# First cross-attention in two slots a batch, on pairs of 64-row score tiles

**Trace summary.** How to read it: one execution, slowest core, us unless ns; L and a number is a source line. 1 busy time by engine, 2 the same in 40 slices (tenths; PEclk the granted TensorE clock), 3 DMA queues, 4 the chain that set the end, 5 groups by cost and what they waited for, 6 DMA issues and landing times.

```text
span 1081.2 us, 28451 instructions
## 1 busy us (share of the span) xinstructions
PE 992.3 (92%) x10050; PEld 843.9 (78%) x10050; DVE 641.1 (59%) x1682; ACT 574.9 (53%) x2310; POOL 322.9 (30%) x231
## 2 busy tenths in 40 slices
PE   4999999987888898799999998899999997977998
PEld 3888888865666666599899998788888886756997
DVE  4677777776688886655611122566666665665443
ACT  2655666542777776444444443566655554543443
POOL 1323322236677784300000000232222335102232
PEclk9999999999899998599999999999999998959999
DMA  6222222232200000000000000000000001000000
GB/s 221 78 77 71 64 78 78 78 125 119 79 1 0 0 0 1 1 1 1 1 2 1 1 1 1 1 2 0 0 0 0 0 1 67 1 0 1 10 10 20
DMA packets 40031, 32.16 MB, mean 30 GB/s; under 512 B 34450, under 2 KB 35748, under 8 KB 39332
## 3 DMA queue, kind: packets, MB, share of 16 engines
q1 hardware_dynamic: 39364, 27.49, 8.0%
q0 software_dynamic: 608, 3.88, 1.0%
HBM read 21.92 MB, written 9.44 MB: 29 GB/s over the span
## 4 chain that ended last, share of the span: by engine, by line
PE 76%; DVE 10%; ACT 6%; issue 5%; POOL 1%; DMA 1%; DVEq 0%; ACTq 0%; SPq 0%; POOLq 0%
PE PJ L1398 11%; PE S L392 6%; PE PJ L372 6%; PE MX L435 5%; PE TP L404 4%; PE PJ L378 3%; PE OV L426 3%; PE OV L423 3%; ACT arena L499 3%; PE S L80 3%; PE OV L1633 3%; PE S L82 3%; PE S L81 3%; PE TP L80 2%; PE PJ L80 2%
## 5 line engine op out<-in xcount | busy, mean ns | idle before, releaser
L499 ACT ACTIVATE arena<-S,small 128x128 f32<-128x128 f32 x512 | 181.4, 380 | 84.7 <-DVE small L585 84.7
L694 POOL TENSOR_TENSOR arena<-arena,small 128x512 f32<-128x512 f32 x128 | 133.3, 1042 | 309.5 <-DVE small L591 309.5
L585 DVE TENSOR_REDUCE small<-S 128x4 f32<-128x512 f32 x128 | 82.5, 686 | 84.5 <-PE S L392 84.5
L1398 PEld LDWEIGHTS PJ<-W,arena 128*128 128x128 f32 x1024 | 122.7, 192 | 4.9 <-ACT arena L1465 0.2
L1398 PE MATMUL PJ<-W,arena 128*128 128x128 f32 x1024 | 123.1, 275 | 0.0
L499 ACT ACTIVATION_READ_ACCUMULATOR arena<-S,small 128x1 f32 x512 | 112.2, 219 | 0.0
L232 POOL TENSOR_TENSOR rstd<-st,consts 128x12 f32<-128x12 f32 (+1 forms) x12 | 19.8, 1651 | 300.5 <-DVE st L224 300.5
L862 ACT ACTIVATE arena<-S,small 128x120 f32<-128x120 f32 x256 | 89.8, 378 | 34.0 <-DVE small L935 34.0
L1465 ACT ACTIVATE arena<-S,b1T 128x512 f32<-128x512 f32 x64 | 43.9, 690 | 92.6 <-PE S L82 92.3
L1496 DVE SCALAR_TENSOR_TENSOR X<-PJ,arena,X 128x128 f32 (+1 forms) x96 | 27.0, 344 | 111.1 <-PE PJ L1398 111.1
L597 DVE COPY arena<-TP 128x512 f32<-128x512 f32 x128 | 86.9, 679 | 0.2 <-PE TP L404 0.2
(11 more groups left out here) (278 smaller groups left out, 2244.9 us busy)
## 6 DMA issues: line engine op xcount, KB each, us to landing
v_scratch<-arena SPq DMA_DIRECT2D x16, 512.0 KB, 2.6
arena<-v_scratch SPq DMA_DIRECT2D x16, 512.0 KB, 4.1
W<-in_W SPq DMA_DIRECT2D x2, 2048.0 KB, 10.2
wqkv<-in_wqkv POOLq DMA_DIRECT2D x1, 1536.0 KB, 6.9
W<-in_w13T POOLq DMA_DIRECT2D x1, 1152.0 KB, 5.3
X<-in_x SPq DMA_DIRECT2D x1, 1024.0 KB, 5.1
out<-X SPq DMA_DIRECT2D x4, 256.0 KB, 2.2
ctxT<-in_ctxT SPq DMA_DIRECT2D x1, 960.0 KB, 10.4
```

Source lines behind the costliest of these rows:

```text
L499: ins = act.activation(t.P[u][:, j * 128:(j + 1) * 128], m.S[u % 2][:, j * 128:(j + 1) * 128], ACT.Exp, bias=t.negmax[u][:, j:j + 1], accu ...
L585: v.tensor_reduce(t.negmax[u], m.S[u % 2][:, :].rearrange("p (j k) -> p j k", j=HU), AX.X, ALU.max, negate=True).then_inc(s["negmax_ready" ...
L694: po.tensor_tensor(P, P, t.inverse[u].unsqueeze(2).to_broadcast([128, HU, 128]), ALU.mult)\
L1398: ins = pe.matmul(m.PJ[e % 2][:, i * D:(i + 1) * D], H[:, c * GT + i * T:c * GT + (i + 1) * T], m.w["W2"][:, (e * C0 + c) * D:(e * C0 + c ...
```

**Timings so far.**

| what | value |
|---|---|
| time, median of 3 runs | 1083.77 us (1081.38 to 1083.96) |
| profiled execution: own time / span | 1083.1 us / 1081.2 us |
| busy over the span: TensorE, VectorE, ScalarE, GpSimd | 992.3, 641.1, 574.9, 322.9 us |
| window 250 to 270 us: TensorE, VectorE, ScalarE, GpSimd busy; granted clock | 14.73, 13.44, 2.70, 16.30 us of 20; 0.99 |
| window 270 to 290 us: the same | 17.19, 12.27, 14.02, 9.71 us of 20; 0.75 |
| window 310 to 330 us: the same | 17.73, 17.05, 15.59, 15.43 us of 20; 1.00 |

**Reference program.**

```python
q = split_heads(queries @ Wq + bq)
k = split_heads(keys @ Wk + bk)
v = split_heads(values @ Wv + bv)
scores = jnp.einsum('bhqd,bhkd->bhqk', q, k) / jnp.sqrt(jnp.float32(HD))
scores = jnp.where(mask, jnp.float32(-1000000000000000.0), scores)
attn = jax.nn.softmax(scores, axis=-1)
ctx = jnp.einsum('bhqk,bhkd->bhqd', attn, v)
ctx = ctx.transpose(0, 2, 1, 3).reshape(b, sq, d)
return ctx @ Wo + bo
```

**Modification.** The heads are dealt to four tiles (quads) of 4 heads. Two tiles make a pair: one uses rows 0 to 63 of the array, the other rows 64 to 127, so that key blocks need 8 head positions where they had 16. A batch has two slots with a pair each, over four score banks. Probabilities are transposed by a plain product with the identity. GpSimd takes over the spread of the reciprocals, the placing of the values and the high part of the W1 split from ScalarE. The tokens and queries of the first two batches are made among the last work of the self-attention. The normalisation, in all stages, becomes a scalar_tensor_tensor with a broadcast reciprocal deviation. In the self-attention one projection moves ahead of the value products.

```diff
-    return v.tensor_scalar(dst, m.X[:, bass.ds(b * D, D)], m.mean[:, bass.ds(b, 1)], m.rstd[:, bass.ds(b, 1)],
-                           ALU.subtract, ALU.mult)
+    return v.scalar_tensor_tensor(dst, m.X[:, bass.ds(b * D, D)], m.mean[:, bass.ds(b, 1)],
+                                  m.rstd[:, bass.ds(b, 1)].to_broadcast([128, D]), ALU.subtract, ALU.mult)
...
+        if not known_last(b):
+            project(b + 1, 1 - p, "q", 1)
         if not known_first(b):
             values(b - 1, 1 - p, 1)
         if not known_last(b):
-            project(b + 1, 1 - p, "q", 1)
...
     if layer == 0:
+        cross0_tokens_tensor(pe, m, 0, 0)
+        cross0_tokens_tensor(pe, m, 1, 1)
         context_values_tensor(pe, m, range(4, 6))
...
     if layer == 0:
+        cross0_project_tensor(pe, m, 0, 0)
+        cross0_project_tensor(pe, m, 1, 1)
         context_values_tensor(pe, m, range(6, B // 2))
...
+        cross0_xT_scalar(act, m, 0, 0)
+        cross0_xT_scalar(act, m, 1, 1)
+        loaded(act, m, "x0")
+        cross0_q_scalar(act, m, 0, 0)
+        cross0_q_scalar(act, m, 1, 1)
...
+        loaded(v, m, "x0")
+        scale_bias(v, m, "x0bq", XHD)
+        cross0_tokens_vector(v, m, 0, 0)
+        cross0_tokens_vector(v, m, 1, 1)
...
+        cross0_q_vector(v, m, 0, 0)
+        cross0_q_vector(v, m, 1, 1)
...
+    t.S = [m.S[0], m.S[1], m.PJ[0], m.PJ[1]]
...
-    def scores(b, p, u):
-        n = U * b + u
-        if u == 0:
+    def scores(b, p, v):
+
+        if v == 0:
             pe.wait_ge(s["q_ready"], b + 1)
             pe.wait_ge(s["kblk_ready"], b + 1)
-        need(pe, s["exp_done"], n - 1)
-        mask = m.maskb[:, bass.ds(b * KL, KL)].unsqueeze(1).to_broadcast([128, HU, KL])
-        pe.matmul(m.S[u % 2][:, 0:HU * KL].rearrange("p (j k) -> p j k", j=HU), m.identb[:, :], mask,
-                  start=True, stop=False)
-        cols = slice(HU * KL * u, HU * KL * (u + 1))
-        split_product(pe, m.S[u % 2][:, 0:HU * KL], t.qT[p], (t.Kblk[p][0][:, cols], t.Kblk[p][1][:, cols]),
-                      start=False).then_inc(s["scores_ready"], 1)
-
-    def transpose_probs(n, u):
-        pe.wait_ge(s["exp_done"], n + 1)
-        need(pe, s["probsT_ready"], n - 1)
-        for j in range(HU):
-            ins = pe.transpose(m.TP[u % 2][0:KL, j * 128:(j + 1) * 128], t.P[u][:, j * KL:(j + 1) * KL], m.ident)
-        ins.then_inc(s["probsT_in_psum"], 1)
-
-    def values(b, p, u):
-        n = U * b + u
-        pe.wait_ge(s["probsT_ready"], n + 1)
-        if u == 0:
+        need(pe, s["exp_done"], QUAD * b + 2 * v - 2)
+        mask = m.maskb[:, bass.ds(b * KL, KL)].unsqueeze(1).to_broadcast([128, QUAD, KL])
+        for g in (2 * v, 2 * v + 1):
+            pe.matmul(t.S[g][:, 0:QK].rearrange("p (j k) -> p j k", j=QUAD), m.identb[:, :], mask, start=True, stop=False)
+        for i, (query, key) in enumerate(((1, 0), (0, 1), (0, 0))):
+            for g in (2 * v, 2 * v + 1):
+                rows, cols = slice(64 * (g % 2), 64 * (g % 2) + 64), slice(QK * v, QK * (v + 1))
+                ins = pe.matmul(t.S[g][:, 0:QK], t.qT[p][query][rows, :], t.Kblk[p][key][rows, cols],
+                                start=False, stop=(i == 2))
+                if i == 2:
+                    ins.then_inc(s["scores_ready"], 1)
+
+    def transpose_probs(b, v):
+        for g in (2 * v, 2 * v + 1):
+            n = QUAD * b + g
+            pe.wait_ge(s["exp_done"], n + 1)
+            need(pe, s["probsT_ready"], n - 1)
+            for j in range(QUAD):
+                ins = pe.matmul(m.TP[g % 2][0:KL, j * 128:(j + 1) * 128], t.P[g][:, j * KL:(j + 1) * KL], m.ident,
+                                start=True, stop=True)
+            ins.then_inc(s["probsT_in_psum"], 1)
...
+        scores(b, p, 0)
+        if not (isinstance(b, int) and b + 2 >= B):
+            cross0_tokens_tensor(pe, m, b + 2, p)
+        if not known_first(b):
+            transpose_probs(b - 1, 1)
+        if not (isinstance(b, int) and b < 2):
+            output(b - 2)
+        if not known_first(b):
+            values(b - 1, 1 - p, 0)
+        scores(b, p, 1)
+        if not known_first(b):
+            transpose_inverse(b - 1)
+        transpose_probs(b, 0)
+        if not (isinstance(b, int) and b + 2 >= B):
+            cross0_project_tensor(pe, m, b + 2, p)
+        if not known_first(b):
+            values(b - 1, 1 - p, 1)
...
+        if not (isinstance(b, int) and b + 2 >= B):
+            cross0_tokens_vector(v, m, b + 2, p)
+        if not (isinstance(b, int) and b < 2):
+            divide(b - 2)
+        maxima(b, 0)
+        maxima(b, 1)
+        if not known_first(b):
+            take_probsT(b - 1, 2)
+            take_probsT(b - 1, 3)
+            inverses(b - 1, 1 - p)
+        if not (isinstance(b, int) and b < 2):
+            take_output(b - 2)
+        maxima(b, 2)
+        maxima(b, 3)
+        take_probsT(b, 0)
+        take_probsT(b, 1)
+        if known_last(b):
+            moments_vector(v, m, 2, 0)
+        if not (isinstance(b, int) and b + 2 >= B):
+            cross0_q_vector(v, m, b + 2, p)
...
-            ins = po.tensor_tensor(part.rearrange("p (h k) -> p h k", h=H),
-                                   keys[:, bass.ds(b * KL, KL)].unsqueeze(1).to_broadcast([128, H, KL]),
-                                   m.headmask.unsqueeze(2).to_broadcast([128, H, KL]), ALU.mult)
+            ins = po.tensor_tensor(part.rearrange("p (j k) -> p j k", j=2 * QUAD),
+                                   keys[:, bass.ds(b * KL, KL)].unsqueeze(1).to_broadcast([128, 2 * QUAD, KL]),
+                                   m.halfmask.unsqueeze(2).to_broadcast([128, 2 * QUAD, KL]), ALU.mult)
...
+    def spread_inverse(b):
+        po.wait_ge(s["inv_done"], b + 1)
+        need(po, s["invT_in_psum"], b)
+        po.tensor_copy(t.spread.rearrange("p (j g d) -> p g j d", j=QUAD, g=QUAD),
+                       t.inverse.rearrange("p (g j) -> p g j", g=QUAD).unsqueeze(3).to_broadcast([128, QUAD, QUAD, XHD]))\
+            .then_inc(s["inv_ready"], 1)
+
+    def place_values(b, p):
+        need(po, s["av_done"], 2 * (b - 1))
+        for g in range(QUAD):
+            own = t.Vblk[p].rearrange("k (g j c) -> k g j c", g=QUAD, j=QUAD)[:, g, :, XHD * g:XHD * (g + 1)]
+            heads = m.V01[0:KL, bass.ds(b * 2 * D + 32 * QUADS[g], 32)].rearrange("k (j c) -> k j c", j=QUAD)
+            ins = po.tensor_copy(own, heads)
+        ins.then_inc(s["vblk_ready"], 1)
+
+    def w1_split(b):
+        piece = w1_piece(b)
+        split_high(po, m, m.w["W1"][:, piece], m.W1hi[:, piece])
+        po.wait_ge(m.split_hi, W1_SPLIT + b + 1)
+        split_low(po, m, m.w["W1"][:, piece], m.W1hi[:, piece], m.W1lo[:, piece])
+
+    def slots(b, p):
+        place_values(b, p)
+        if not known_first(b):
+            if not known_last(b):
+                po.wait_ge(s["scores_ready"], QUAD * b)
+                block(b + 1, 1 - p)
+            spread_inverse(b - 1)
+        w1_split(b)
 
...
-    po.wait_ge(m.att[0]["scores_ready"], U * B)
...
-    po.wait_ge(m.stream_ready, 2)
-    po.memset(m.arena[:, 11520:12544], 0.0).then_inc(m.zeroed, 1)
+    po.wait_ge(m.att[0]["av_done"], GROUPS * B - 1)
+    po.memset(m.arena[:, 10752:11776], 0.0).then_inc(m.zeroed, 1)
...
-    for_batches(po, blocks)
-    po.wait_ge(m.split_hi, W1_SPLIT + B)
-    w1_low(B - 2)
-    w1_low(B - 1)
+    po.wait_ge(m.v01_taken, B // 2)
+    for b in range(B):
+        slots(b, b % 2)
+    spread_inverse(B - 1)
```

More of the change, by code:

```diff
@@ L566, in att_scalar @@
     for_batches(act, slots)
+    if layer == 0:
+        cross0_xT_scalar(act, m, 0, 0)
[3 more added lines that the diff above has]
+        cross0_q_scalar(act, m, 1, 1)
 def att_vector(v, m, layer):
@@ L731 @@
            "inv_done", "inv_ready", "invT_in_psum", "invT_ready", "oT_ready", "out_done", "res_done"]
+QUAD = 4
+QK = QUAD * KL
+QUADS = [0, 2, 1, 3]
 def cr_tiles(m):
@@ L736, in cr_tiles @@
     ar = m.arena
-    t.Kblk = [(m.Kblk_parts[:, H * KL * p:H * KL * (p + 1)], m.Kblk_parts[:, H * KL * (2 + p):H * KL * (3 + p)])
+    t.P = [ar[:, 512 * g:512 * g + QK] for g in range(QUAD)]
+    t.PT = [ar[:, 2048 + 512 * g:2560 + 512 * g] for g in range(QUAD)]
+    t.Kblk = [(m.Kblk_parts[:, 4 * QK * p:4 * QK * p + 2 * QK], m.Kblk_parts[:, 4 * QK * p + 2 * QK:4 * QK * (p + 1)])
               for p in range(2)]
-    t.P = [ar[:, 7680 + 512 * u:7680 + 512 * u + HU * KL] for u in range(U)]
-    t.PT = [ar[:, 9728:10240], ar[:, 10240:10752]]
@@ L741, in cr_tiles @@
     t.qT = [(m.q_parts[:, i * T:(i + 1) * T], m.q_parts[:, (2 + i) * T:(3 + i) * T]) for i in range(2)]
-    t.invT, t.oT = ar[:, 11264:11392], ar[:, 11392:11520]
-    t.Vblk = [ar[0:KL, 11520 + 512 * p:12032 + 512 * p] for p in range(2)]
+    t.q = [ar[:, 8704 + T * p:8704 + T * (p + 1)] for p in range(2)]
+    t.invT, t.oT, t.spread = (ar[:, 8960 + T * i:8960 + T * (i + 1)] for i in range(3))
+    t.Vblk = [ar[0:KL, 10752 + 512 * p:11264 + 512 * p] for p in range(2)]
```

(230 more changed lines are left out.)

**Estimate beforehand.** In the first cross-attention's 9.6 us batch no engine was far from its limit (TensorE busy 8.5 us), the order of waits costing about 1 us. Batches 6 + start 9 + self-attention 1 = 16 us saved: 1068 us, range 1055 to 1079.

**Outcome.** Change in run time: +6.0%.

The change made the kernel slower: 1158.2 us median of 4 runs (1140.91 to 1177.3) against 1083.87 us, a ratio of 1.0598 with a 95% interval of 1.0479 to 1.0718. The ratio counts only the two executions within 1.5% of the shortest (1140.91 and 1155.64 us); the median of all four would give 1.0686. The spread goes with that of TensorE's mean granted clock, from 0.945 in the shortest run to 0.903 in the longest. The profiled execution took 1155.64 us, span 1153.8 us.

A forecast was written before the change was run, and what follows sets the result against it.

The forecast's parts named there:

- the token normalisation falls from 2.30 to 0.35 us: First cross-attention, VectorE: a tensor-tensor form over half-sized key blocks cuts the token normalisation from 2.30 to 0.35 us.
- TensorE rises to about 8.8 us a batch, and the period falls to 9.2: First cross-attention's steady batches: TensorE work goes from 8.5 to about 8.8 us, period from 9.6 to near 9.2, saving 6 us.
- The cost of the transposes: First cross-attention, TensorE: 16 transposes as two-record plain fp32 products add about 1.5 us a batch.
- The gain of the pairs: First cross-attention, TensorE: twelve score products become 24 of 64 rows in overlapping pairs, saving about 1.2 us a batch.
- the deeper score buffers: First cross-attention: with deeper score buffers the batch period is expected near 9.2 us, 16 x 0.4 = 6 us less.
- the start gains 9 us: Start of the first cross-attention: queries made inside the self-attention's tail save 5 us of gap and some 4 us of half-clock work.
- The 5 us of the gap: Between last residual (265.52) and first score product (271.33) TensorE is nearly idle; earlier queries take away 5 us.
- The 4 us of half-clock work: Start of the first cross-attention, granted clock 0.75 from 270 to 290: earlier queries take away some 4 us of half-clock work.
- The reordered self-attention (1 us): Self-attention: its reordering was put at 1 us saved.
- The way to slower: First cross-attention: 64-row pairs don't overlap (TensorE 10 us a batch, +7 us), late GpSimd blocks eat start gain: 1091 us; slower 0.09.

**Why the prediction was wrong.**

**The main cause.** The change runs GpSimd's key-block instructions at the turn of each batch, at the moment when VectorE has two instructions whose inputs both lie in SBUF: the low part of the queries and the token normalisation. Each is held until the key-block instruction beside it ends: 1.91 and 1.87 us, where the same instructions take 0.29 and 0.34 us when the key blocks run elsewhere. TensorE's token transpose, which the change puts right behind the first scores, waits 3.1 us a batch for that, and the maxima come late too. After most of these waits TensorE's granted clock is half (0.50 from 334 to 342 us); after two of them, at 307 and 321 us, it stayed at 1.00. Building the key blocks later in the batch, all work unchanged, took the kernel from 1158.2 to 1087.35 us, and its ratio to the kernel before from 1.0598 to 1.004: nearly all of the loss.

In parts, per batch: the kernel before took 9.73 us, the changed one 15.96 us, the one with the key blocks moved 10.58 us. Two batches of the changed kernel at full clock (first scores at 302.29, 316.14 and 329.52 us, granted clock 1.00) take 13.6 us each on average. So, by difference, about 3.0 us of the added 6.2 are the hold itself (13.6 - 10.58), about 2.3 the half clock that follows it (15.96 - 13.6), and 0.85 the rest, which is told under TensorE's work below.

**The step: the token normalisation falls from 2.30 to 0.35 us, as a tensor-tensor form over half-sized key blocks.** This step failed: it took 1.87 us, about the length of the halved key-block instruction beside it (1.84 us). The prediction had seen in the timeline that the old form ended together with a key-block instruction, and still put part of the price down to the form. In the kernel before with the new form alone it took 2369 ns instead of 2301, and the time did not move (ratio 0.9987). Nor was the batch shorter than before where it did take 0.34 us, with the key blocks moved (10.58 us against 9.73). What sets the normalisation's length is what GpSimd does at that moment. The Trainium skill, page "SBUF — State Buffer", section "Who interferes with whom", says that a VectorE instruction with two SBUF inputs contends with a GpSimd instruction that reads SBUF. In the section "SBUF: two separate sides" the Trainium skill says that whichever of the two starts first gets the shared pair of ports for its whole instruction. The trace agrees for the new form, which starts 0.12 us behind a key-block instruction and takes 1.87 us, and for the query part, 1.91 us against 0.29. The old form, with one tensor and two columns of scalars as inputs, was held as well (2.30 us).

**What was never asked: when the key blocks run, and who waits for the tokens.** The prediction halved the key blocks and left them where they were, and it had no term for a wait of TensorE or a lower clock in the steady stretch. In fact the place moved: GpSimd now starts each batch by waiting for the end of a values product (4.49 us before 329.68 us), which is TensorE's last work before the turn of the batch, and then builds the blocks. Before, a held normalisation cost VectorE 2 us, but TensorE did not wait for it in the steady stretch, and the granted clock there was 1.00.

**The step: TensorE rises to about 8.8 us a batch, and the period falls to 9.2.** This failed too. TensorE's work rose to 9.3 us a batch with the key blocks moved (busy 96.96 us of 110, at 10.58 us a batch) from 8.6 (97.53 of 110, at 9.73). The cost of the transposes was right: a record of the two-record transpose takes 0.122 us (40.9 us for 336) against 0.149 for the transpose instruction, so that 16 transposes add 1.5 us a batch. The gain of the pairs was too high: there are 12 score products of 64 rows a batch, not the 24 that the prediction names, and they run at 0.15 us each (six in 0.91), where the kernel before started whole-array products 0.21 to 0.22 us apart:

```profile
319.45 0.38 PE L81 MATMUL S<-Kblk_parts,q_parts 128*128 128x480 f32 x1
319.66 0.39 PE L82 MATMUL S<-Kblk_parts,q_parts 128*128 128x480 f32 x1
319.88 0.60 PE L784 MATMUL TP<-consts,arena 128*120 128x128 f32 x4
```

That saves 0.8 us where 1.2 were forecast. Nor did the deeper score buffers close the gaps. With the collision out of the way the output product still waited 0.44 us a batch for a token copy that ScalarE made only after four exponentials. Moving this copy ahead took 0.42 us from the batch (10.58 to 10.16) and 7.8 us from the kernel (1087.35 to 1079.51), and only then did the transpose instruction bring 11.9 us more (1067.6 us, 9.45 us a batch).

**The step: the start gains 9 us.** The 5 us of the gap came: the first scores begin at 266.50 instead of 271.33. The 4 us of half-clock work came in part: the granted clock is 1.00 from 262 to 274 us, where it was 0.82, but with the first collisions it is 0.89 from 274 to 290, where it was 0.82. With the key blocks moved alone the clock is 1.00 from 262 to 300 us. That kernel loses 16 x 0.85 = 13.6 us in its batches and is only 4 to 5 us slower than the kernel before, so an estimate by difference gives the start and the rest of the change about the 9 us that were forecast.

**The reordered self-attention (1 us)** was not tried by itself; its last residual is added at 266.70 instead of 265.52, with the first tokens' and queries' work in its tail.

**The way to slower** that was named, pairs that don't overlap and late blocks, was not the one that came: the pairs overlap in part, and the blocks were not late (no instruction of TensorE waited for them). Their place in time did the harm. Nor is it the pairs that lower the clock: with the key blocks moved and the pairs kept, it is 1.00.

Not settled: why the transpose instruction made the kernel 4.6 us slower (1087.35 to 1091.96) while the token copy still stood behind the exponentials. Its clock fell to 0.91 there, with more idle time on TensorE. Whether the transposes or the waiting lowered the clock isn't shown; with the copy moved ahead and the same transpose instruction it is 0.97. Not tried either: leaving the key blocks where the change has them and moving the token transpose later in TensorE's order.

**What to carry to other kernels.**

Before moving work to or on GpSimd, list the VectorE instructions with two SBUF inputs and see in a timeline which of them would run beside it. A short one can take the length of its neighbour, here 1.9 us in place of 0.3, and the form of the instruction was a poor lever where the order of two statements was a strong one. Price a wait on TensorE by what its clock does afterwards too: here the half clock cost 2.3 us a batch beside 3.0 for the wait. And ask of every saved piece of work whether it lies on the loop of waits that sets the batch: the same transpose instruction cost 4.6 us while the output product waited for a late copy and gave 11.9 us once the copy came early.

**What the runs showed that was not expected.**

An fp32r product of 64 rows by 480 columns, paired with one on the other half of the rows, ran at 0.15 us each instead of 0.22 for the whole array, a factor of 1.45, where full overlap would give 2; the self-attention's fp32 pairs, 0.073 against 0.120 us, had 1.6. And the changed kernel's time varied with the granted clock, 1140.91 to 1177.3 us for one program, where the kernel with the key blocks moved stayed within 2.5 us.
